# First norm left to the projections, and the convolution passes written out, in a two-layer audio tower

## The chip, the cores and the metric

The kernel runs on one core of one Trainium2 chip. The metric is the device time of one execution in microseconds (us). Before the change the median of three runs is 1769.48 us, from 1765.82 to 1770.78. The engines are TensorE (PE; its weight loads stand apart as PEld), VectorE (DVE), ScalarE (ACT), GpSimd (POOL) and SyncE (SP), which issues most transfers. A name with a q (SPq, PEq) is the engine's own queue of instructions.

## What is computed

The reference takes 64 sequences of 256 frames with 23 features through five stages. This change touches the end of the first and the second:

```python
# tdnn: five frames side by side -> 252 tokens of 128 features a sequence
y = relu(einsum('blf,of->blo', patches, W) + b)
y = (y - mean(y)) * rsqrt(var(y) + eps) * gamma + beta      # batch norm: h
# attention of layer 0, on the layer norm of h (mean and variance over the 128 features)
x = einsum('btw,wvs->btvs', X, W_proj)                      # 4 projections
y = x[..., 0]
for i in range(3):                                          # causal, by FFT in the reference
    y = irfft(rfft(y) * Ff[None, :, :, i]) * x[..., i + 1]
```

After it come a mixture of experts in which the experts choose tokens, a retention layer and a second mixture in which tokens choose one expert. All of it is float32.

## The kernel before

The stages run one behind the other, each in a block of its own with a barrier at its end. A sequence has 252 tokens, taken as two halves of 126 (HALF). Four halves, that is two sequences, are a quad (QT = 4, 504 tokens), and there are 32 quads (NQ).

`tdnn` leaves `fm`, all tokens with features on the partitions, before the batch norm, and in `bn` its scale and bias. The filters of the convolutions go to DRAM as `filt_dram`.

`first_norm` (L262) runs over the quads with rings of four buffers, in a staggered order that a helper (L94) writes out as a head, a hardware loop and a tail. For each quad ScalarE applies the batch norm to `hn` (L330), TensorE transposes four tiles to `p_h` (L310), ScalarE copies them to `ht`, with tokens on the partitions (L336), and SP stores `ht` to DRAM (L299). VectorE takes statistics (L364) and aggregates them (L368), GpSimd adds eps (L354) and raises to the power -0.5 (L355), VectorE subtracts the mean and scales (L375), TensorE transposes back (L317) and ScalarE copies the result over `fm` (L341). ScalarE's order in a step is copy to tokens of quad n-1, batch norm of quad n, copy to features of quad n-4.

`convolutions` (L382) makes two passes (PASSES) over 64 of the 128 channels each, in a hardware loop on TensorE, ScalarE and VectorE; the code for SP and GpSimd is written out for both passes. A pass has two parts. First come the projections: 64 banks of PSUM (`p_p`, a ring of four), 32 with the tiles of `fm` as they are and 32 with the tokens reversed (`rev`). A bank takes four matmuls (L483, two instructions each) against `w_proj`, whose half for the pass SP loads. VectorE makes reversed tiles 0 and 2, GpSimd 1 and 3 (L449); ScalarE copies each bank into `x_buf` (L519). Then come 48 steps of the convolutions: a step takes a filter block in `toep`, a ring of three, of which SP loads two parts (L467, L469), ScalarE raises the lower part to the upper partitions (L522) and GpSimd lowers the other (L551). TensorE multiplies (L503, L504) and VectorE multiplies by the next projection (L576, and L582 in the last third). The loads of a block wait until the convolution three steps back has used it. Pass 1 begins with GpSimd storing the result of pass 0 (L531).

The lines that order ScalarE's and VectorE's part of a pass:

```python
with act.Fori(0, PASSES) as g:
    for n, (o, q) in enumerate(banks()):   # 64 bank copies
        ...
    for m in range(STEPS):                 # 48 raised filter blocks
```

Of the kernel before, what the change touches and what calls it, by code (L numbers as in the profile page):

```python
# [21 lines left out]
ALU = mybir.AluOpType  # L22
# [239 lines left out]
def first_norm(nc, k, d, ident, bn, fm, w_proj, h0_dram):  # L262


    ctx = ExitStack()
    with ctx:
        U = 4
        hn = k.sb(ctx, "hn", [F, U, QN])
        ht = k.sb(ctx, "ht", [HALF, U, QF])
        xn = k.sb(ctx, "xn", [HALF, U, QF])  # L270
        lst = k.sb(ctx, "lst", [HALF, U, QT, 6])
        lmv = k.sb(ctx, "lmv", [HALF, U, QT, 2])
        lve = k.sb(ctx, "lve", [HALF, U, QT])
        lrs = k.sb(ctx, "lrs", [HALF, U, QT])
        nhalf = k.sb(ctx, "nhalf_b", [HALF, QT])
        p_h = [k.ps(ctx, f"p_h{u}") for u in range(U)]
        p_x = [k.ps(ctx, f"p_x{u}") for u in range(U)]

        hn_ready = k.sem("hn_ready")
        w_in = k.sem("w_in_b")  # L280
        h_done = k.sem("h_done")
# [3 lines left out]
        rstd_done = k.sem("rstd_done_b")  # L285
        pool_step = k.sem("pool_step_b")
        dve_step = k.sem("dve_step_b")
        xn_ready = k.sem("xn_ready")
        xt_done = k.sem("xt_done")
        fm_copied = k.sem("fm_copied")  # L290
        block = ctx.enter_context(nc.Block())

        @block.sync
        def _(sp):
            sp.dma_start(w_proj[:, :, :], d["w_proj"][:, 0, :, :]).then_inc(w_in, 16)
# [6 lines left out]
            sp.wait_ge(w_in, 16)  # L302

        @block.tensor
        def _(pe):
            def to_tokens(n, u, i):
# [6 lines left out]
            def to_features(n, u, i):  # L313
                pe.wait_ge(xn_ready, n + 1)
                pe.wait_ge(fm_copied, n + 1)
                for j in range(QT):
                    m = pe.transpose(p_x[u][:, j * HALF:(j + 1) * HALF], xn[:, u, j * F:(j + 1) * F],  # L317
                                     ident[0:HALF, 0:HALF])
                m.then_inc(xt_done, 1)

            staggered(pe, U, ((0, to_tokens), (3, to_features)))

        @block.scalar
        def _(act):
            act.sem_inc(ht_copied, U)
            for u in range(U):
                act.sem_inc(h0_out[u], 16)

            def batch_norm(n, u, i):
                act.activation(hn[:, u, :], fm[:, bass.ds(n * QN, QN)], ACT.Identity,  # L330
                               bias=bn[:, 1:2], scale=bn[:, 0:1]).then_inc(hn_ready, 1)

            def copy_tokens(n, u, i):
                act.wait_ge(h_done, n + 1)
                act.wait_ge(h0_out[u], i * 16 + 16)
                act.activation(ht[:, u, :], p_h[u][0:HALF, :], ACT.Copy).then_inc(ht_copied, 1)  # L336

            def copy_features(n, u, i):
                act.wait_ge(xt_done, n + 1)
                apart(act)  # L340
                act.activation(fm[:, bass.ds(n * QN, QN)], p_x[u][:, 0:QN], ACT.Copy).then_inc(fm_copied, 1)  # L341

            staggered(act, U, ((1, copy_tokens), (0, batch_norm), (4, copy_features)))

        @block.gpsimd
        def _(pool):
            ch = Chain(pool, pool_step)
            ch.link(pool.memset(nhalf[:, :], -0.5))
            with pool.Fori(0, NQ // U) as i:
                for u in range(U):  # L350
                    pool.wait_ge(var_done, i * U + u + 1)
                    apart(pool)
                    pc = Chain(pool, pool_step, i, U, 1 + u)
                    pc.link(pool.tensor_scalar(lve[:, u, :], lmv[:, u, :, 1], EPS, None, ALU.add))  # L354
                    pool.tensor_tensor(out=lrs[:, u, :], in0=lve[:, u, :], in1=nhalf[:, :], op=ALU.pow).then_inc(rstd_done, 1)  # L355

        @block.vector
        def _(dve):
            dve.sem_inc(fm_copied, U)

            def token_stats(n, u, i):
# [4 lines left out]
                apart(dve)  # L366
                for j in range(QT):
                    m = dve.bn_aggr(lmv[:, u, j, :], lst[:, u, j, :])  # L368
                m.then_inc(var_done, 1)

            def normed(n, u, i):
                dve.wait_ge(fm_copied, n + 1)
                dve.wait_ge(rstd_done, n + 1)
                for j in range(QT):
                    m = dve.tensor_scalar(xn[:, u, j * F:(j + 1) * F], ht[:, u, j * F:(j + 1) * F],  # L375
                                          lmv[:, u, j, 0:1], lrs[:, u, j:j + 1], ALU.subtract, ALU.mult)
                m.then_inc(xn_ready, 1)

            staggered(dve, U, ((1, token_stats), (2, normed)))


def convolutions(nc, k, d, fm, w_proj, filt_dram, att_dram):  # L382
# [13 lines left out]
    with ctx:  # L396
# [7 lines left out]
        rev = k.sb(ctx, "rev", [F, QT, HALF])  # L404
# [34 lines left out]
        def reverse(eng, g, q, j):  # L439
# [9 lines left out]
            eng.tensor_copy(rev[:, j, :], fm[:, at:at + HALF][:, ::-1]).then_inc(rev_ready[j % 2], 1)  # L449

        @block.sync
        def _(sp):
            for g in range(PASSES):
                for m in range(STEPS):
                    s, c = m // NW, (m % NW) * QC
                    kind, first = ((0, 1), (1, 0), (0, 1))[s]
                    if g + 1 < PASSES and m == STEPS // 2:
                        sp.wait_ge(proj_copied, (g + 1) * BANKS + 4)
                        sp.dma_start(w_proj[:, :, :], d["w_proj"][:, g + 1, :, :]).then_inc(w_in, 16)
# [10 lines left out]
            sp.wait_ge(w_in, 16 * PASSES)  # L470
# [37 lines left out]
        def _(act):  # L508
            act.sem_inc(proj_copied, 4)
            with act.Fori(0, PASSES) as g:  # L510
                for n, (o, q) in enumerate(banks()):
                    if n == 0:
                        act.wait_ge(prod_done, g * STEPS + 4)
                    if n == BANKS // 2:
                        act.wait_ge(att_stored, g * STORES + 1)
                    act.wait_ge(proj_done, g * BANKS + n + 1)
                    dst = x[:, o, :, :, :].rearrange("t h p (c b) -> t h (p c) b", b=B)[:, :, :, 2 * q:2 * q + 2]
                    src = p_p[n % 4][0:HALF, :].rearrange("t (b h k) -> t h k b", b=2, h=2)
                    act.activation(dst, src, ACT.Copy).then_inc(proj_copied, 1)  # L519
# [40 lines left out]
        def _(dve):  # L560
            dve.memset(x_buf[:, 0:B], 0.0).then_inc(zeros_set, 1)
            dve.sem_inc(prod_done, 4)
            dve.sem_inc(w_in, 16)
            with dve.Fori(0, PASSES) as g:
                for q in range(NQ):
                    for j in (0, 2):
                        reverse(dve, g, q, j)
# [1347 lines left out]
def audio_tower(nc, d, out):  # L1915
    top = ExitStack()
    with top:
# [9 lines left out]
        with front:  # L1927
            fm = k.sb(front, "fm", [F, TOK])
            w_proj = k.sb(front, "w_proj", [F, 2, 2 * WIDE])
            early = ExitStack()  # L1930
            with early:
                ident = k.sb(early, "ident_e", [128, 128])
                tdnn(nc, k, d, ident, small, bn, fm, filt_dram)
                first_norm(nc, k, d, ident, bn, fm, w_proj, h0_dram)
            convolutions(nc, k, d, fm, w_proj, filt_dram, att_dram)
# [29 lines left out]
def constants():  # L1965
# [20 lines left out]
            "first_row": np.repeat(L * np.arange(B, dtype=np.float32), EP)[None, :],  # L1986
            "kk": np.arange(NK, dtype=np.float32).reshape(NK, 1)}
# [45 lines left out]
```

## Time and profile before

| | us |
|---|---|
| median of three runs | 1769.48 |
| profiled execution | 1765.4 |
| its span, first to last instruction | 1763.6 |
| TensorE busy | 1541.0 (87%) |
| VectorE busy | 938.8 (53%) |
| ScalarE busy | 825.6 (47%) |
| GpSimd busy | 775.9 (44%) |
| first norm | 55.2 to 143.3 |
| projections, pass 0 and pass 1 | 143.3 to 205.1 and 300.4 to 362.4 |
| convolutions, pass 0 and pass 1 | 206.5 to 295.7 and 363.8 to 453.4 |

Busy times of an engine are the union of its instructions. An instruction may overlap the one before it on its engine, so its mean time is more than what it adds. The granted clock is TensorE's, 1.00 for 2.4 GHz and 0.50 for 1.2 GHz. What stands in square brackets at the end of a timeline row is idle time of the engine ahead of the instruction, and what ended it.

### The profile page before, as it was taken

How to read it: one execution, taken by the hardware profiler on the slowest of the kernel's cores; microseconds unless marked ns; L12 is line 12 of the kernel's file. 1: busy time of each engine (PE TensorE's matmuls, PEld its weight loads, DVE VectorE, ACT ScalarE, POOL GpSimd, SP SyncE). 2: the span in 40 equal slices, each digit the busy share in tenths (PEclk: the TensorE clock that was granted, in tenths of full speed). 3: DMA queues.
4: the chain of work that ended last, by engine and by line, in shares of the span. 5: the costliest groups of instructions: out<-in, count | busy, mean ns of one | idle time of the engine just before them, and what ended most of it. 6: DMA issues, size and time to landing. Idle time of an engine off the chain costs nothing. (4 is left out here: it accounts for less than half of the span.)

```text
span 1763.6 us, 43023 instructions
## 1 busy us (share of the span) xinstructions
PE 1541.0 (87%) x13365; PEld 1239.7 (70%) x13366; DVE 938.8 (53%) x2944; ACT 825.6 (47%) x1586; POOL 775.9 (44%) x1190
## 2 busy tenths in 40 slices
PE   8679998999276579999999879999999972999999
PEld 5468998999265447787788745555655542999998
DVE  4781434234278824455555647777777772333333
ACT  7675533643175333333333145766766641444443
POOL 0351432333254467766666322565555565212111
PEclk9558999999665589999999989999999995999999
DMA  6331164246696421111111030111111112333332
GB/s 169 110 100 41 49 176 140 91 118 177 191 260 184 140 74 53 51 46 47 46 47 43 1 121 20 48 40 36 44 41 41 36 48 75 99 103 101 102 101 93
DMA packets 156333, 154.40 MB, mean 88 GB/s; under 512 B 35258, under 2 KB 141356, under 8 KB 155688
## 3 DMA queue, kind: packets, MB, share of 16 engines
q1 hardware_dynamic: 139304, 119.32, 23.0%
q0 software_dynamic: 16896, 33.33, 6.7%
q8 instruction: 81, 1.33, 0.3%
q14 instruction: 52, 0.43, 0.1%
HBM read 99.63 MB, written 52.93 MB: 87 GB/s over the span
## 5 line engine op out<-in xcount | busy, mean ns | idle before, releaser
L943 POOL DMA_INDIRECT xs_f<-xn_dram,rows x240 | 228.5, 952 | 112.9 <-issue 68.2
L1869 ACT ACTIVATE hid_i<-p_ui,b1e 128x256 f32<-128x256 f32 x280 | 117.6, 471 | 178.3 <-PE p_ui L1822 176.7
L1607 DVE TENSOR_TENSOR probs_g<-p_sc,decay 126x1008 f32<-126x1008 f32 x128 | 153.7, 1200 | 62.6 <-PE p_sc L1374 61.3
L1563 POOL DMA_INDIRECT xs_dram<-xs,idx x128 | 129.1, 1009 | 84.3 <-DVE idx L1675 44.7
L503 PE MATMUL p_c<-x_buf,toep 126*126 126x128 f32 x768 | 149.2, 276 | 8.2 <-ACT toep L522 5.6
L1068 ACT ACTIVATE hid<-p,b 128x512 f32<-128x512 f32 x128 | 88.0, 687 | 126.3 <-PE p L999 125.2
L504 PE MATMUL p_c<-x_buf,toep 126*126 126x128 f32 x768 | 147.1, 273 | 0.0
L1833 PE MATMUL p_yi<-w,hid_i 128*128 x1120 | 138.8, 277 | 1.4 <-issue 0.8
L1822 PE MATMUL p_ui<-xt_i,w1e 128*128 128x256 f32 x560 | 134.1, 383 | 1.3 <-issue 1.3
L1833 PEld LDWEIGHTS p_yi<-w,hid_i 128*128 128x128 f32 x1120 | 130.4, 192 | 5.4 <-issue 4.1
L1010 PEld LDWEIGHTS p<-w,hid 128*64 128x64 f32 x2048 | 111.1, 137 | 23.6 <-ACT hid L1068 17.4
L1023 PE MATMUL p_of<-y_f,back 128*126 128x128 f32 x1024 | 120.1, 276 | 6.0 <-DVE h L1110 3.3
L503 PEld LDWEIGHTS p_c<-x_buf,toep 126*126 126x126 f32 x768 | 114.7, 189 | 11.0 <-issue 5.7
L999 PE MATMUL p<-xg,w 128*128 128x512 f32 x256 | 117.2, 601 | 5.5 <-ACT xg L1058 3.8
L1023 PEld LDWEIGHTS p_of<-y_f,back 128*126 128x126 f32 x1024 | 116.5, 191 | 7.6 <-issue 4.6
L1010 PE MATMUL p<-w,hid 128*64 128x128 f32 x2048 | 118.9, 274 | 0.0
L504 PEld LDWEIGHTS p_c<-x_buf,toep 126*126 126x126 f32 x768 | 114.8, 189 | 0.0
L522 ACT ACTIVATE toep<-toep 64x504 f32<-64x504 f32 x96 | 59.3, 621 | 116.9 <-DMA toep<-filt_dram 116.8
L551 POOL COPY toep<-toep 64x504 f32<-64x504 f32 x96 | 57.9, 606 | 122.2 <-DMA toep<-filt_dram 121.9
L1822 PEld LDWEIGHTS p_ui<-xt_i,w1e 128*128 128x128 f32 x560 | 102.1, 192 | 13.1 <-issue 1.9
L1799 POOL COPY b1e<-b 128x4 f32 x70 | 13.1, 188 | 218.3 <-ACT hid_i L1869 211.7
L519 ACT ACTIVATE x_buf<-p_p 126x512 f32<-126x512 f32 x128 | 79.0, 617 | 53.7 <-PE p_p L483 53.7
(236 smaller groups left out, 3183.8 us busy)
## 6 DMA issues: line engine op xcount, KB each, us to landing
toep<-filt_dram SPq DMA_DIRECT2D x192, 158.0 KB, 3.2
xs_i<-xs_dram SPq DMA_DIRECT2D x70, 128.0 KB, 2.0
h_i<-h_dram SPq DMA_DIRECT2D x70, 128.0 KB, 2.0
out<-res SPq DMA_DIRECT2D x70, 128.0 KB, 1.7
h_dram<-ht SPq DMA_DIRECT2D x32, 252.0 KB
att_dram<-x_buf POOLq DMA_DIRECT2D x16, 504.0 KB, 8.5
h<-h_dram SPq DMA_DIRECT2D x16, 504.0 KB
att<-att_dram SPq DMA_DIRECT2D x64, 126.0 KB
```

The source lines that it names most:

```text
L503: pe.matmul(to, near, x[:, o, :, p, ch * B:(ch + 1) * B], start=True, stop=False)
L504: m = pe.matmul(to, far, x_blocks[:, 0:y0 + 1:y0, :], start=False, stop=True)
L943: pool.indirect_dma_start(xs[:, c % 2, b, :], None, xn_dram[:, :], bass.IndirectOffsetOnAxis(ap=rows[:, p, b * EP + c:b * EP + c + 1], axi ...
L999: pe.matmul(p_1[(c * 4 + j) % 3][:, 0:G * SLOTS], w1[:, 2 * c + e, f * F:(f + 1) * F], xg[:, c % 2, :, e * SLOTS:(e + 1) * SLOTS], start=T ...
L1010: m = pe.matmul(p_2[half][e * SLOTS:(e + 1) * SLOTS, b * F:(b + 1) * F], hid[:, c % 2, e, f, half * G // 2 + b, :], w2[:, 2 * c + e, f, :] ...
L1023: m = pe.matmul(p_o[0:HALF, (b * 2 + half) * F:(b * 2 + half + 1) * F], back[:, c % 2, b, e, half * HALF:(half + 1) * HALF], y[:, p, e, 2 ...
L1068: act.activation(hid[:, c % 2, e, f, :, :], p_1[(c * 4 + j) % 3][:, 0:G * SLOTS].rearrange("f (b s) -> f b s", b=G), ACT.Gelu, bias=b1[:, ...
L1563: pool.indirect_dma_start(xs_dram[:, :], bass.IndirectOffsetOnAxis(ap=idx[:, w, j:j + 1], axis=0), xs[:, w, j * F:(j + 1) * F], None).then ...
L1607: dve.tensor_tensor(probs[:, n % 2, :, :].rearrange("t (r p) x -> t r (p x)", p=2), p_s[0:HALF, :, 0:2 * HALF], decay[:, :, :].rearrange(" ...
L1822: m = pe.matmul(p_u[u][c // 2][:, c % 2 * RB:(c % 2 + 1) * RB], w1e[:, u, c * F:(c + 1) * F], xt[:, u, :], start=True, stop=True)
L1833: m = pe.matmul(p_y[u][:, r * F:(r + 1) * F], hid[:, u, c, r * 128:(r + 1) * 128], w2[:, bass.ds(e * (CH * F) + c * F, F)], start=(c == 0) ...
L1869: m = act.activation(hid[:, u, c, :], p_u[u][c // 2][:, c % 2 * RB:(c % 2 + 1) * RB], ACT.Relu, bias=b1e[:, u, c:c + 1])
```

## The change

The norm over the features is no longer applied to the tokens. Its mean is taken out of the weights: a matmul with `center` (identity less 1/128) gives the centred weights of both passes in `p_w`, which ScalarE copies to `w_proj` and `w_next`. Its scale is applied where the projections leave PSUM: `scale[:, 0]` for tokens in order and, by a matmul with a reversed identity (`turn`), `scale[:, 1]` for reversed ones. The batch norm now works in place in `fm`. The transposes back, VectorE's subtract-and-scale and the copies to features go; GpSimd raises four quads at once. ScalarE runs the norm of quad n ahead of the copy of quad n-2.

In the convolutions the loop over the passes is written out on all engines. VectorE copies the banks, with the multiplication by the scale, in place of ScalarE; ScalarE makes reversed tiles 0 and 2 in place of VectorE. `rev` has no memory of its own but lies in the last of the three filter blocks, so SP waits for the projections before it loads the third block of a pass. The weights of pass 1 come from `w_next` on ScalarE, not from DRAM.

```diff
+            w_raw, center and turn are loaded in place of w_proj
+            for n in range(NQ):                                    # TensorE
                 pe.wait_ge(hn_ready, n + 1)
                 pe.wait_ge(ht_copied, n + 1)
                 for j in range(QT):
-                    m = pe.transpose(p_h[u][0:HALF, j * F:(j + 1) * F], hn[:, u, j * HALF:(j + 1) * HALF], ident[:, :])
+                    at = n * QN + j * HALF
+                    m = pe.transpose(p_h[n % U][0:HALF, j * F:(j + 1) * F], fm[:, at:at + HALF], ident[:, :])
                 m.then_inc(h_done, 1)
-            staggered(pe, U, ((0, to_tokens), (3, to_features)))
+            pe.wait_ge(w_in, 48)
+            pe.matmul(p_w[:, :], center[:, :], w_raw[:, :], start=True, stop=True).then_inc(w_centered, 1)
+            pe.wait_ge(rstd_done, NQ // U)
+            pe.matmul(p_t[0:HALF, 0:NT], turn[:, :], scale[:, 0, :], start=True, stop=True).then_inc(turned, 1)
...
-            staggered(act, U, ((1, copy_tokens), (0, batch_norm), (4, copy_features)))
+            def copy_tokens(n):
+                u = n % U
+                act.wait_ge(h_done, n + 1)
+                act.wait_ge(h0_out[u], n // U * 16 + 16)
+                since(act, var_done, n + 1 - U)
+                act.activation(ht[:, u, :], p_h[u][0:HALF, :], ACT.Copy).then_inc(ht_copied, 1)
+            for n in range(NQ + 2):
+                if n < NQ:
+                    batch_norm(n)
+                if n > 1:
+                    copy_tokens(n - 2)
+            act.wait_ge(w_centered, 1)
+            (copies of p_w to w_proj and w_next)
...
+            for i in range(NQ // U):                               # GpSimd
+                pool.wait_ge(var_done, (i + 1) * U)
+                at = slice(i * U * QT, (i + 1) * U * QT)
+                since(pool, rstd_done, i)
+                ch.link(pool.tensor_scalar(lve[:, :], lmv[:, at, 1], EPS, None, ALU.add))
+                pool.tensor_tensor(out=scale[:, 0, at], in0=lve[:, :], in1=nhalf[:, :], op=ALU.pow).then_inc(rstd_done, 1)
...
+            for n in range(NQ):                                    # VectorE
                 dve.wait_ge(ht_copied, n + 1 + U)
+                since(dve, var_done, n + 1 - U)
                 (four bn_stats, then four bn_aggr)
-            staggered(dve, U, ((1, token_stats), (2, normed)))
+            dve.wait_ge(turned, 1)
+            dve.tensor_copy(scale[:, 1, :], p_t[0:HALF, 0:NT]).then_inc(dve_step, 1)
```

and in `convolutions`:

```diff
-        rev = k.sb(ctx, "rev", [F, QT, HALF])
+        rev = toep[:, TR - 1, :, :].rearrange("f c t -> f (c t)")[:, 0:QN].rearrange("f (j t) -> f j t", j=QT)
...
-                    if g + 1 < PASSES and m == STEPS // 2:
-                        sp.wait_ge(proj_copied, (g + 1) * BANKS + 4)
-                        sp.dma_start(w_proj[:, :, :], d["w_proj"][:, g + 1, :, :]).then_inc(w_in, 16)
+                    if m == TR - 1:
+                        sp.wait_ge(proj_done, (g + 1) * BANKS)
...
-            with pe.Fori(0, PASSES) as g:
-                pe.wait_ge(w_in, g * 16 + 16)
+            for g in range(PASSES):
+                pe.wait_ge(w_in, g + 1)
...
-            with act.Fori(0, PASSES) as g:
-                (the 64 bank copies)
+            for g in range(PASSES):
+                for q in range(NQ):
+                    for j in (0, 2):
+                        reverse(act, g, q, j)
                 for m in range(STEPS):
                     (raise block m)
+                    if m == TR:
+                        act.activation(w_proj[:, :, :].rearrange("f o k -> f (o k)"), w_next[:, :], ACT.Copy).then_inc(w_in, 1)
...
-            with dve.Fori(0, PASSES) as g:
-                (reversed tiles 0 and 2)
+            for g in range(PASSES):
+                for n, (o, q) in enumerate(banks()):
+                    (the waits that ScalarE had)
+                    dst = x[:, o, :, :, :].rearrange("t h p (c b) -> t h (p c) b", b=B)[:, :, :, 2 * q:2 * q + 2]
+                    src = p_p[n % 4][0:HALF, :].rearrange("t (b h k) -> t h k b", b=2, h=2)
+                    by = scale[:, 1 - o, q * QT:(q + 1) * QT].rearrange("t (b h) -> t h b", h=2)
+                    by = by.unsqueeze(2).to_broadcast([HALF, 2, 2 * WIDE, 2])
+                    dve.tensor_tensor(dst, src, by, ALU.mult).then_inc(proj_copied, 1)
```

## Rows read from the trace of the kernel before

**Rows 1.** Stretches: length, busy us (instructions) of PE, PEld, DVE, ACT, POOL, clock, DMA share, GB/s.
```profile
55.20:143.30 88.10, 63.08 (x256) 49.55 (x256) 72.31 (x385) 57.22 (x96) 44.76 (x64) 0.50 0.29 96
143.30:206.50 63.20, 61.76 (x512) 61.56 (x513) 14.52 (x64) 40.28 (x66) 20.52 (x67) 0.96 0.06 17
206.50:295.80 89.30, 86.52 (x768) 85.28 (x768) 38.05 (x63) 28.88 (x47) 27.26 (x45) 1.00 0.62 172
...
300.40:305.80 5.40, 5.40 (x27) 5.40 (x28) 0.00 (x0) 1.27 (x3) 0.00 (x0) 0.53 0.01 3
```

**Rows 2.** Timeline, first norm, one quad: start, length (us), engine, line, operation.
```profile
102.83 0.60 ACT L336 ACTIVATE ht<-p_h 126x512 f32<-126x512 f32 x1 [0.72 <-PE p_h L310]
...
103.32 0.80 ACT L330 ACTIVATE hn<-fm,bn 128x504 f32 x1
103.46 0.87 DVE L364 BATCH_NORM_STATS2 lst<-ht 126x6 f32<-126x128 f32 x4
104.02 0.58 ACT L341 ACTIVATE fm<-p_x 128x504 f32 x1
...
104.17 1.11 PE L310 MATMUL p_h<-ident_e,hn 128*126 128x128 f32 x4 [0.54 <-ACT hn L330]
...
104.73 1.09 DVE L375 TENSOR_SCALAR xn<-ht,lmv,lrs 126x128 f32<-126x128 f32 x4
```

**Rows 3.** Timeline, first batch norm; copies to tokens: ns min/median/max, first and last start.
```profile
55.19 0.81 ACT L330 ACTIVATE hn<-fm,bn 128x504 f32<-128x504 f32 x1 [4.33 <-PEq L139]
...
L336 ACT ACTIVATE ht<-p_h x32: 597/597/598, 57.2 to 135.8; 126x512 f32<-126x512 f32 x32
```

**Rows 4.** Timeline, end of the first norm and first projection.
```profile
137.40 0.38 DVE L368 BATCH_NORM_AGGREGATE lmv<-lst 126x2 f32<-126x6 f32 x4
...
138.39 1.04 POOL L355 TENSOR_TENSOR lrs<-lve,nhalf_b 126x4 f32<-126x4 f32 x1
...
141.91 0.59 ACT L341 ACTIVATE fm<-p_x 128x504 f32<-128x504 f32 x1 [1.28 <-PE p_x L317]
...
143.33 8.87 PE L483 MATMUL p_p<-w_proj,fm 128*126 128x128 f32 x56 [1.52 <-DVE x_buf L561]
```

**Rows 5.** Groups of GpSimd: count, busy us, mean ns, idle before; a wider power.
```profile
L964 POOL TENSOR_TENSOR lrs_h<-lve_h,nhalf_f 126x32 f32<-126x32 f32 x3 | 16.4, 5462 | 0.2
```

**Rows 6.** Timeline, VectorE in the next stage: statistics, and what follows their aggregation.
```profile
485.29 0.87 DVE L812 BATCH_NORM_STATS2 lst_d<-h 126x6 f32<-126x128 f32 x4
...
486.49 0.73 DVE L805 TENSOR_TENSOR h<-att,h 126x256 f32<-126x256 f32 x2
```

**Rows 7.** Timeline, pass change: TensorE, and ScalarE's third and fourth bank copies.
```profile
295.36 0.38 PE L504 MATMUL p_c<-x_buf,toep 126*126 126x128 f32 x2
300.39 5.87 PE L483 MATMUL p_p<-w_proj,fm 128*126 128x128 f32 x29 [4.65 <-issue]
...
305.75 0.62 ACT L519 ACTIVATE x_buf<-p_p 126x512 f32<-126x512 f32 x1 [0.94 <-PE p_p L483]
306.63 0.62 ACT L519 ACTIVATE x_buf<-p_p 126x512 f32<-126x512 f32 x1 [0.26 <-PE p_p L483]
```

**Rows 8.** Timeline, first convolution of pass 0; filter loads: count, KB, us to landing.
```profile
206.51 0.46 PE L503 MATMUL p_c<-x_buf,toep 126*126 126x128 f32 x2 [1.43 <-ACT toep L522]
...
toep<-filt_dram SPq DMA_DIRECT2D x192, 158.0 KB, 3.2
```

**Rows 9.** Groups, as in rows 5: bank copies, products, raised blocks, a short scaled copy.
```profile
L519 ACT ACTIVATE x_buf<-p_p 126x512 f32<-126x512 f32 x128 | 79.0, 617 | 53.7 <-PE p_p L483 53.7
L576 DVE TENSOR_TENSOR x_buf<-p_c,x_buf 126x512 f32<-126x512 f32 x64 | 44.3, 691 | 81.3 <-PE p_c L504 81.3
L582 DVE TENSOR_TENSOR x_buf<-p_c,x_buf 126x256 f32<-126x256 f32 x64 | 33.8, 606 | 26.4 <-PE p_c L504 26.4
L522 ACT ACTIVATE toep<-toep 64x504 f32<-64x504 f32 x96 | 59.3, 621 | 116.9 <-DMA toep<-filt_dram 116.8
L755 ACT ACTIVATE xn_d<-h,lbi_d,lrs_d 126x128 f32<-126x128 f32 x128 | 52.7, 482 | 78.7 <-POOL lbi_d L784 78.6
```

More of the change, by code:

```diff
@@ L259, in _, with first_norm @@
             ch.link(dve.tensor_tensor(bn[:, 1:2], small[:, 1:2], rs[:, 2:3], ALU.subtract))
-def first_norm(nc, k, d, ident, bn, fm, w_proj, h0_dram):
+def first_norm(nc, k, d, ident, bn, fm, w_proj, w_next, scale, h0_dram):
     ctx = ExitStack()
@@ L294, in _ @@
         def _(sp):
-            sp.dma_start(w_proj[:, :, :], d["w_proj"][:, 0, :, :]).then_inc(w_in, 16)
+            for name, to in (("w_proj", w_raw), ("center", center), ("turn", turn)):
+                sp.dma_start(to[:, :], d[name]).then_inc(w_in, 16)
             with sp.Fori(0, NQ // U) as i:
@@ L327, in _, with batch_norm @@
                 act.sem_inc(h0_out[u], 16)
[L329 to L333, printed above, removed]
+            def batch_norm(n):
+                part = fm[:, n * QN:(n + 1) * QN]
+                act.activation(part, part, ACT.Identity, bias=bn[:, 1:2], scale=bn[:, 0:1]).then_inc(hn_ready, 1)
+            def copy_tokens(n):
+                u = n % U
                 act.wait_ge(h_done, n + 1)
-                act.wait_ge(h0_out[u], i * 16 + 16)
+                act.wait_ge(h0_out[u], n // U * 16 + 16)
+                since(act, var_done, n + 1 - U)
                 act.activation(ht[:, u, :], p_h[u][0:HALF, :], ACT.Copy).then_inc(ht_copied, 1)
[L338 to L341, printed above, removed]
-            staggered(act, U, ((1, copy_tokens), (0, batch_norm), (4, copy_features)))
+            for n in range(NQ + 2):
[4 more added lines that the diff above has]
+            act.wait_ge(w_centered, 1)
+            act.activation(w_proj[:, :, :].rearrange("f o k -> f (o k)"), p_w[:, 0:4 * WIDE], ACT.Copy).then_inc(w_copied, 1)
+            act.activation(w_next[:, :], p_w[:, 4 * WIDE:8 * WIDE], ACT.Copy).then_inc(w_copied, 1)
         @block.gpsimd
@@ L348, in _ @@
             ch.link(pool.memset(nhalf[:, :], -0.5))
[L349 to L355, printed above, removed]
+            for i in range(NQ // U):
[4 more added lines that the diff above has]
+                pool.tensor_tensor(out=scale[:, 0, at], in0=lve[:, :], in1=nhalf[:, :], op=ALU.pow).then_inc(rstd_done, 1)
         @block.vector
         def _(dve):
-            dve.sem_inc(fm_copied, U)
-            def token_stats(n, u, i):
+            for n in range(NQ):
+                u = n % U
                 dve.wait_ge(ht_copied, n + 1 + U)
+                since(dve, var_done, n + 1 - U)
                 for j in range(QT):
@@ L365, in token_stats, with convolutions @@
                 Chain(dve, dve_step, n, 1).link(m)
-                apart(dve)
                 for j in range(QT):
-                    m = dve.bn_aggr(lmv[:, u, j, :], lst[:, u, j, :])
+                    m = dve.bn_aggr(lmv[:, n * QT + j, :], lst[:, u, j, :])
                 m.then_inc(var_done, 1)
[L371 to L377, printed above, removed]
-            staggered(dve, U, ((1, token_stats), (2, normed)))
-def convolutions(nc, k, d, fm, w_proj, filt_dram, att_dram):
+            dve.wait_ge(turned, 1)
+            dve.tensor_copy(scale[:, 1, :], p_t[0:HALF, 0:NT]).then_inc(dve_step, 1)
+def convolutions(nc, k, d, fm, w_proj, w_next, scale, filt_dram, att_dram):
     ctx = ExitStack()
@@ L448, in reverse @@
             at = (q * QT + j) * HALF
-            eng.tensor_copy(rev[:, j, :], fm[:, at:at + HALF][:, ::-1]).then_inc(rev_ready[j % 2], 1)
+            back = fm[:, at:at + HALF][:, ::-1]
+            m = eng.activation(rev[:, j, :], back, ACT.Copy) if j % 2 == 0 else eng.tensor_copy(rev[:, j, :], back)
+            m.then_inc(rev_ready[j % 2], 1)
         @block.sync
@@ L469, in _ @@
                     sp.dma_start(toep[SHIFT:128, m % TR, :, L:2 * L + SHIFT], rows(c + 2)).then_inc(high_in[m % TR], 16)
-            sp.wait_ge(w_in, 16 * PASSES)
         @block.tensor
@@ L1929, in audio_tower @@
             w_proj = k.sb(front, "w_proj", [F, 2, 2 * WIDE])
+            w_next = k.sb(front, "w_next", [F, 4 * WIDE])
+            scale = k.sb(front, "scale", [HALF, 2, NT])
             early = ExitStack()
@@ L1933, in audio_tower @@
                 tdnn(nc, k, d, ident, small, bn, fm, filt_dram)
-                first_norm(nc, k, d, ident, bn, fm, w_proj, h0_dram)
-            convolutions(nc, k, d, fm, w_proj, filt_dram, att_dram)
+                first_norm(nc, k, d, ident, bn, fm, w_proj, w_next, scale, h0_dram)
+            convolutions(nc, k, d, fm, w_proj, w_next, scale, filt_dram, att_dram)
         k.clear_sems()
```

55 lines of the change are left out of this document (21 added, 34 removed).

## The prediction

> **What bounds the kernel now.** The chain that ended last is read first and set aside: it shows only the closing mixture, which the edit does not touch. All that is edited ends before 455 us, so I read the stretches by engine next, then the timeline inside each. In the first norm (55.2 to 143.3 us) no engine is full: VectorE is busy for 72 of 88 us, TensorE for 63 at the lower of its two clock levels, 1.2 GHz (granted clock 0.50) [rows 1]. A quad (two samples, four tiles of 126 tokens) comes every 2.54 us: the first of its 32 copies to tokens starts at 57.2, the last at 135.8 [rows 3]. VectorE works through nearly all of that, and 1.09 us of it are the four subtract-and-scale operations, here from 104.73 [rows 2]. In the projections the roles are reversed: TensorE is busy for 61.8 of 63.2 us [rows 1], and the engine that empties its PSUM banks only follows. At the change from pass 0 to pass 1 TensorE stands still for 4.65 us with nothing named as releaser but "issue" [rows 7].
>
> **The first norm, per quad.** Removed: four subtract-and-scale operations on VectorE, 1.09 us per quad; four transposes back on TensorE; one ScalarE copy to features, 0.58 us [rows 2]. What stays:
> - VectorE: four statistics and four aggregations. In the next stage, where the same pair runs with constant semaphore counts and no extra no-op, the instruction behind it starts 1.20 us after the first statistic (485.29 to 486.49) [rows 6].
> - ScalarE: norm and copy to tokens. Instructions of it that wait for nothing overlap a little: the copy that starts at 102.83 lets the norm start at 103.32, and that one the next at 104.02 [rows 2]. So 0.49 + 0.70 = 1.19 us.
> - TensorE: four transposes, 1.11 us at 1.2 GHz [rows 2]. I expect it to stay at that level, where it is today with twice as many transposes.
> - The store of the tokens (252 KB a quad): the DMA engines are busy for 0.29 of 88.1 us, 0.80 us a quad [rows 1].
>
> Today ScalarE runs in lockstep with TensorE: its copy to tokens stands ahead of the next quad's norm and sits idle until the transposes are done, 0.72 us at 102.83 [rows 2]. With ScalarE norming two quads ahead the transposes have finished before it asks for them, and the three rings of four buffers leave room. So I take 1.25 us: 1.20 and 0.05 for the waits added in front of the copy (h_done, the store, var_done) and of the statistics (var_done). Behind the copy's wait on var_done the next norm is queued, and so TensorE; it asks for the quad four back and should never be last. Ends: 1.19 (nothing added) and 1.60 (0.80 + 0.60 of ScalarE end to end, 0.20 for waits).
>
> Start: norms 0, 1 and 2 go first, so copy 0 starts at 55.19 + 3 x 0.70 = 57.29 [rows 3], and its statistics 0.63 later [rows 2], at 57.92. The last aggregation ends at 57.92 + 31 x 1.25 + 1.29 = 97.96 (1.29: 1.20 and the tail of the last one).
>
> **The new tail.** GpSimd now raises 16 columns to a power at once, for four quads together. Four columns take 1.04 us [rows 4] and 32 take 5.46 [rows 5]: 0.158 us a column, so 2.93 us for 16. Seven of the eight are hidden (3.5 of every 5 us); the last is on the path. Today the power ends 1.65 us after the last aggregation (137.78 to 139.43), of which 0.61 is not the power: 3.54 us after. Then the turning matmul (two instructions at 1.2 GHz, an estimate of 0.7 us from the 1.11 of four transposes) and VectorE's copy of it (0.3): 102.5. The centring matmul and its two copies to w_proj and w_next fit beside the power; so do SP's three loads in place of one, ahead of the first store. From the last operation of the block to the first projection it is 0.83 us today (142.50 to 143.33) [rows 4]: 103.33, against 143.33. **Gain 40.0 us**; with the ends 41.9 and 29.1.
>
> **The pass change.** Today TensorE's last convolution ends at 295.74 and its first projection of pass 1 starts at 300.39 [rows 7]. The code is a loop whose body holds some 2,560 matmuls and weight loads (512 + 513 and 768 + 768 [rows 1]), and the gap stands exactly at the jump back. Then it runs at 1.2 GHz (granted clock 0.53 until 305.8 [rows 1]): the third bank is copied out from 305.75, 5.36 us after the start, where three banks at the 0.88 us of 2.4 GHz would be 2.64 [rows 7]. Written out, four banks of credit and weights that ScalarE copied at step 3 await it, and VectorE reaches the first bank copy 1.1 us after its last product; nothing else is late. 4.65 + 2.7, less 0.2: **gain 7.1 us**. Ends: 7.3, and 3.2 if a pause like that before the convolutions (1.43) remains and takes the clock with it.
>
> **The start of the convolutions, twice.** Today 1.43 us pass there: ScalarE copies the last bank, then raises the first filter block, and TensorE waits for that [rows 8]. After, VectorE copies the bank (0.69 for 0.617) while ScalarE has raised block 0 (0.62) behind its last reversal [rows 9]: 1.43 - 0.62 + 0.07 = 0.88, a gain of 0.55 each. Against it: the third filter block lies where the reversed tiles are, so SP holds its load, and all loads queued behind it, until the last projection. It lands 3.2 us after its issue [rows 8], the raise takes 0.62 [rows 9]: the first half is ready at 4.1 us, TensorE wants it at 0.88 + 2 x 1.80 = 4.48 (768 matmuls in 86.5 us [rows 1], 16 a step). The second half is as close (5.0 against 5.38). **Gain 1.1 us**; ends 1.2, and a loss of 4 if that block and those behind it are late by 2 to 3 us each time.
>
> **The projections.** The bank copies go from ScalarE (0.617 us) to VectorE, where the same amount from PSUM times another operand takes 0.691 [rows 9]. TensorE makes a bank in 0.88 us [rows 7], or 0.97 with reversed tiles (61.8 less 32 x 0.88 less 2.7 for the slow start of the next part leaves 30.9 for those 32 [rows 1]); four banks of credit hide the copy. New in it is the pattern: stores in runs of two elements, 256 bytes apart. VectorE's scattered product takes 0.606 us for half the elements, and a second one behind it adds 33.8/32 - 0.606 = 0.45 [rows 9]. At that rate a bank would be 0.90: a loss of 64 x 0.02 = 1.3 us in the plain half. I take 0. Reversals on ScalarE: between 0.16 us (a quarter of the 0.62 for 504 columns from SBUF to SBUF) and 0.48 (128 columns with scale and bias) each [rows 9], twice in 0.97 us, with some 0.7 us from the release of a tile to its next use. I take 0.3 and a cost of 0; even 0.48 just fits.
>
> A rule of the Trainium skill speaks against both moves: Advanced Engine Details and Errata, The Read-Write Bubble, calls ScalarE the engine closer to PSUM and VectorE the one closer to SBUF. The rows on the bank copy agree, by 0.07 us; by the rule, and were the copies on the path, the sum would lose 128 x 0.07 = 9.5 us. They are not on it.
>
> **Sum.** 40.0 + 7.1 + 1.1 = 48.2 us. The profiled execution took 1765.4 (span 1763.6): 1717. It lies 4 us under the median of the runs, 1769.5, from which I subtract: **1721 us**.
>
> **Rivals.**
> 1. ScalarE's waits do not hide, and a quad takes 1.60 us: 31 x 0.35 = 10.9 less, 1732. For it: the copy gets three waits where it has two, and each of the two engines, at 1.19 and 1.20, is late as soon as the other is. Against it: the copy at 104.02 has a wait of its own and still overlaps the norm ahead of it [rows 2]. Chance 0.17.
> 2. The third filter block is late, twice 2 to 3 us: 1727. The margin is 0.4 us. Chance 0.07.
> 3. The change doesn't do what it says: quads stay in lockstep at 2.54 us, because some ring is one short. 31 x 1.29 = 40 us less: 1761. Against it, each ring has four places and asks three or four back. Chance 0.04.
> 4. VectorE becomes the bound of the projections. If stores in runs of two cost what single ones do, and do not overlap, a bank is 2 x 0.606 = 1.21 us: 128 x (1.21 - 0.925) = 36 less, 1758. Chance 0.04.
> 5. **Slower than before**: the same, and the reads cost as well. The source of the copy hops 1 KB in PSUM at every element. Priced like the scattered store (0.606 - 0.346 = 0.26 for 256, 0.52 for 512) a bank takes 1.73 us: 128 x 0.805 = 103 lost, 1824. It decides from 1.30 us a bank (0.925 + 48.2/128). The Trainium skill has that as a rule (Advanced Engine Details and Errata, Memory Cachelines: accesses that change the line each time pay a penalty, and PSUM's lines are two FP32 values). Against it stands ScalarE's copy with these very patterns, 0.617 us, where its plain one takes 0.597 [rows 3, 9]. Chance 0.03.
>
> **How the numbers follow.** My forecast has 0.65. A measurement of this kernel can tell about 0.3% (5 us) from no change. All cases but the fifth are faster by more than that; with a little left for what I don't see: faster 0.95, same 0.02, slower 0.03. The range reaches down by the better ends (50.4 us) and the spread of the runs to 1713, and up past rivals 1 and 2 to 1738, which leaves out about 0.15.
>
> **What would show it.** Copies to tokens every 1.2 to 1.3 us, VectorE without holes; the power 2.9 us long; the first projection near 103; no gap at the pass change and a granted clock of 1.0 through it; 0.9 us before each convolution block; bank copies of 0.7 to 0.9 us, every 0.88 or 0.97. Wrong would make it: copies to tokens that wait for var_done or a store, bank copies over 1 us, or TensorE waiting for the third filter block.

## The result, and the profile after

The kernel after takes 1720.98 us (median of 4 runs, 1720.81 to 1723.52), the kernel before 1769.68 beside it (4 runs): the ratio over all runs is 0.9732, with a 95% interval of 0.9715 to 0.9749 (the two medians alone give 0.9725). The forecast was 1721.

| us, in the profiled executions | before | after |
|---|---|---|
| execution, span | 1765.4, 1763.6 | 1721.1, 1719.3 |
| start to first norm | 55.19 | 55.57 |
| first norm to first projection | 88.14 | 45.80 |
| projections, pass 0 and pass 1 | 61.75, 62.01 | 62.32, 60.82 |
| wait ahead of the convolutions, each | 1.43 | 0.78 |
| convolutions, pass 0 and pass 1 | 89.2, 89.7 | 90.6, 90.4 |
| TensorE idle between the passes | 4.65 | 0 |
| rest | 1310.1 | 1312.4 |

The two profiled executions differ by 44.3 us, the medians by 48.7: the profiled execution of before lay 4 us under its median. The last stretch of the table, which the edit does not touch, is 2.3 us longer in this execution of after, and the convolutions are 2.0 longer. Over all the kernels below one convolution part took between 88.1 and 91.8 us and the last stretch between 1309.0 and 1314.5; the kernel before with one edit has 91.7 and 1314.5. So I read both as scatter.

The page's head, and the stretches of the kernel after (columns as in [rows 1]):

```profile
span 1719.3 us, 41566 instructions
...
PE 1508.9 (88%) x13241; PEld 1206.9 (70%) x13242; DVE 964.2 (56%) x2817; ACT 768.1 (45%) x1558; POOL 756.2 (44%) x1142
```

```profile
55.50:101.40 45.90, 27.85 (x133) 18.33 (x133) 37.15 (x258) 38.53 (x66) 25.55 (x16) 0.80 0.59 189
101.40:163.70 62.30, 62.29 (x512) 60.48 (x512) 43.62 (x63) 20.46 (x66) 19.07 (x65) 0.97 0.04 12
...
164.50:254.90 90.40, 86.83 (x769) 85.54 (x770) 38.03 (x62) 29.03 (x47) 27.77 (x46) 1.00 0.63 173
254.90:315.70 60.80, 60.62 (x514) 58.66 (x512) 44.67 (x65) 20.34 (x66) 25.38 (x73) 1.00 0.24 69
```

The first norm is half as long, with VectorE and ScalarE both busy for over 80% of it. In the projections VectorE is now busy three times as long as in [rows 1], ScalarE half as long, and TensorE as full as before.

One quad of the first norm (timeline; answers to [rows 2]):

```profile
80.00 0.66 ACT L336 ACTIVATE ht<-p_h 126x512 f32<-126x512 f32 x1
80.23 0.66 PE L314 MATMUL p_h<-ident_e,fm 128*126 128x128 f32 x4 [0.52 <-ACT fm L329]
80.43 0.38 DVE L368 BATCH_NORM_AGGREGATE lmv<-lst 126x2 f32<-126x6 f32 x4
80.48 0.88 ACT L329 ACTIVATE fm<-fm,bn 128x504 f32<-128x504 f32 x1
80.72 0.86 DVE L365 BATCH_NORM_STATS2 lst<-ht 126x6 f32<-126x128 f32 x4
81.18 0.67 ACT L336 ACTIVATE ht<-p_h 126x512 f32<-126x512 f32 x1
```

Copy, norm, copy on ScalarE, 1.18 us apart and with no idle time in brackets; statistics, aggregation, statistics on VectorE the same. Only TensorE waits, for the norm. In the whole stage ScalarE sits idle once ahead of a copy, the last one (0.35 us), when VectorE is behind anyway.

The end of the block (timeline; answers to [rows 4]):

```profile
95.75 0.38 DVE L368 BATCH_NORM_AGGREGATE lmv<-lst 126x2 f32<-126x6 f32 x4
96.22 0.26 POOL L355 TENSOR_SCALAR lve<-lmv 126x16 f32<-126x16 f32 x1 [1.43 <-DVE lmv L368]
96.56 2.93 POOL L356 TENSOR_TENSOR scale<-lve,nhalf_b 126x16 f32<-126x16 f32 x1
...
99.54 0.79 PE L319 MATMUL p_t<-scale,turn 126*126 126x128 f32 x2 [5.99 <-POOL scale L356]
100.37 0.29 DVE L371 COPY scale<-p_t 126x128 f32<-126x128 f32 x1 [4.24 <-PE p_t L319]
...
101.37 0.55 PE L476 MATMUL p_p<-w_proj,fm 128*126 128x128 f32 x1 [1.04 <-DVEq L552]
```

The first convolution of pass 0, and TensorE at the pass change (timeline; answers to [rows 7, 8]):

```profile
164.47 0.48 PE L496 MATMUL p_c<-x_buf,toep 126*126 126x128 f32 x2 [0.78 <-DVE x_buf L564]
...
254.65 0.38 PE L497 MATMUL p_c<-x_buf,toep 126*126 126x128 f32 x2
254.87 2.37 PE L476 MATMUL p_p<-w_proj,fm 128*126 128x128 f32 x20
```

The projection starts 0.22 us after the last pair of convolution matmuls, which is the pitch of such a pair: nothing is between them.

The bank copies and the reversals (by line: ns min/median/max, first and last start; answers to [rows 9]):

```profile
L564 DVE TENSOR_TENSOR x_buf<-p_p,scale x128: 691/693/694, 103.5 to 315.7; 126x512 f32<-126x512 f32 x128
...
L443 ACT ACTIVATE toep<-fm x128: 291/309/311, 117.6 to 314.6; 128x126 f32<-128x126 f32 x128
L443 POOL COPY toep<-fm x128: 286/292/295, 117.7 to 314.8; 128x126 f32<-128x126 f32 x128
```

### The profile page after: what moved, and what is told of

It reads as the page before. It is cut to its first block and busy times, and to the rows that moved or that the text cites. A ratio compares the mean times of both kernels' runs of the same rounds, so it can differ in the third digit from the quotient of the medians.

```text
span 1719.3 us, 41566 instructions
## 1 busy us (share of the span) xinstructions
PE 1508.9 (88%) x13241; PEld 1206.9 (70%) x13242; DVE 964.2 (56%) x2817; ACT 768.1 (45%) x1558; POOL 756.2 (44%) x1142
## 5 line engine op out<-in xcount | busy, mean ns | idle before, releaser
L508 ACT ACTIVATE toep<-toep 64x504 f32<-64x504 f32 x96 | 59.5, 622 | 118.2 <-DMA toep<-filt_dram 118.0
L564 DVE TENSOR_TENSOR x_buf<-p_p,scale 126x512 f32<-126x512 f32 x128 | 88.6, 692 | 34.9 <-PE p_p L476 34.9
```

The lines of the kernel that those rows point to most:

```text
L564: dve.tensor_tensor(dst, src, by, ALU.mult).then_inc(proj_copied, 1)
```

## The experiments

The theory is that of the prediction: the first norm ran in lockstep and now runs at the pace of two full engines; the jump back of TensorE's loop cost a pause and a slow start; the rest hides. Each experiment undoes or adds one part.

**The kernel after, once more,** beside those that follow.

> The changed kernel once more, beside the runs below: 1721 us by every theory. It fixes what a difference of the runs below is taken from.

1720.63 us (1717.47 to 1722.55, 5 runs) against 1766.71 of before: 0.9738 [0.9711, 0.9764]. Its first norm took 45.80 us again. The old order, one quad ahead, three statistics and the passes written out in the kernel before were measured beside 1769.39 of before, the eight tiles in the kernel before beside 1768.87. Between such groups the ratios are to be compared, not the times.

**ScalarE's old order.** The work that was taken away stays away; only the lead of ScalarE is undone.

```diff
-            for n in range(NQ + 2):
+            for n in range(NQ + 1):
+                if n > 0:
+                    copy_tokens(n - 1)
                 if n < NQ:
                     batch_norm(n)
-                if n > 1:
-                    copy_tokens(n - 2)
```

> The changed kernel with ScalarE's old order in the first norm: copy to tokens of quad n-1, then norm of quad n. Theory (two parts were needed, fewer operations and norming ahead): ScalarE waits for the transposes in every quad, which then lasts copy 0.60 + norm 0.80 less their overlap 0.11, + transposes 0.67 at 2.4 GHz or 1.11 at 1.2, + 0.15: 2.1 to 2.5 us, so the first norm is 31 x (0.9 to 1.3) = 28 to 40 us longer than with 1.18: 1749 to 1761 us. Rival (VectorE set the pace, so taking its operations away is all that counts): 1721 to 1724 us.

1759.53 us (1757.2 to 1762.19, 4 runs), 0.9951 [0.9935, 0.9966]. The quads come every 2.49 us, and the stage is 86.5 us long against 45.8. Its timeline:

```profile
82.05 0.60 ACT L336 ACTIVATE ht<-p_h 126x512 f32<-126x512 f32 x1 [1.20 <-PE p_h L314]
82.54 0.80 ACT L329 ACTIVATE fm<-fm,bn 128x504 f32<-128x504 f32 x1
82.67 0.87 DVE L365 BATCH_NORM_STATS2 lst<-ht 126x6 f32<-126x128 f32 x4 [1.21 <-ACT ht L336]
...
83.39 1.11 PE L314 MATMUL p_h<-ident_e,fm 128*126 128x128 f32 x4 [1.38 <-ACT fm L329]
...
84.54 0.60 ACT L336 ACTIVATE ht<-p_h 126x512 f32<-126x512 f32 x1 [1.20 <-PE p_h L314]
```

Norm, transposes and copy follow each other in a ring, and each engine waits for the next, though VectorE no longer subtracts and scales. So with the operations gone the order is worth some 40 us. As an estimate 14 of them (31 x 0.45) hang on the four transposes, which are part of the ring and take 1.11 us at 1.2 GHz here, 0.66 in the kernel after. The subtract-and-scale, the transposes back and the copy to features are worth 1.6 us by themselves (88.1 to 86.5): the ring alone, 2.49 us, is nearly as long as the quad before, 2.54 us. The other half, the new order with the old operations, was not run. VectorE would then still be busy for 72.31 us [rows 1], 2.26 a quad, so as an estimate the order alone could give no more than 31 x 0.28 = 9 us: the two parts need each other.

**One quad ahead.**

```diff
-            for n in range(NQ + 2):
+            for n in range(NQ + 1):
                 if n < NQ:
                     batch_norm(n)
-                if n > 1:
-                    copy_tokens(n - 2)
+                if n > 0:
+                    copy_tokens(n - 1)
```

> The changed kernel with ScalarE norming one quad ahead of its copy, not two. Theory (a copy asks for its quad 0.49 + 0.70 us after that quad's norm, the transposes end 0.03 + 0.67 us after it at 2.4 GHz or 1.14 at 1.2): no wait or hardly one, 1720 to 1723 us. Rival (two ahead are needed, each quad waits for some 0.3 to 0.5 us): 1730 to 1736 us.

1722.17 us (1719.85 to 1725.02), 0.9741 [0.9727, 0.9754]: no different from the kernel after. The stage is 47.05 us long, 1.25 more. Idle time stands ahead of two copies to tokens only, the first (0.51 us) and the last (0.71). The 1.25 us arise between them (timeline):

```profile
79.10 0.59 ACT L336 ACTIVATE ht<-p_h 126x512 f32<-126x512 f32 x1
...
79.25 2.09 PE L314 MATMUL p_h<-ident_e,fm 128*126 128x128 f32 x7 [0.20 <-ACT fm L329]
...
80.41 0.60 ACT L336 ACTIVATE ht<-p_h 126x512 f32<-126x512 f32 x1
...
81.60 0.59 ACT L336 ACTIVATE ht<-p_h 126x512 f32<-126x512 f32 x1
```

Here the granted clock is 0.50, and the copies come after 1.30 and 1.19 us in turn: four transposes take 1.11 us (those begun at 79.25 end at 80.36), and the copy at 80.41 starts behind them and behind the norm, without the usual overlap of 0.1 us. From 63.4 to 73.6 us the clock is 1.00, and they come every 1.18 us, as in the kernel after at either level. So the first quad of lead buys nearly everything, and the second hides the longer transposes at 1.2 GHz.

**Three statistics.**

```diff
-                for j in range(QT):
+                for j in range(QT - 1):
                     m = dve.bn_stats(...)
...
-                    m = dve.bn_aggr(..., lst[:, u, j, :])
+                    m = dve.bn_aggr(..., lst[:, u, min(j, QT - 2), :])
```

> The changed kernel with three statistics of a quad in place of four; the fourth tile takes the third's, so part of the norm is left out. VectorE's work per quad falls by 0.19 us to about 0.99. Theory (ScalarE, at 0.49 + 0.70 us, is as slow as VectorE): quads still come every 1.17 to 1.19 us, the time is the same within 1 us, 1720. Rival (VectorE alone sets the pace of 1.18): quads come every 1.0 us, 31 x 0.18 = 5.6 us less, 1715 us.

1718.92 us (1717.29 to 1724.41), 0.9726 [0.9709, 0.9743]: no different from the kernel after. The stage is 45.24 us instead of 45.80. The timeline:

```profile
80.17 0.66 ACT L336 ACTIVATE ht<-p_h 126x512 f32<-126x512 f32 x1
80.40 0.38 DVE L368 BATCH_NORM_AGGREGATE lmv<-lst 126x2 f32<-126x6 f32 x4
...
80.65 0.88 ACT L329 ACTIVATE fm<-fm,bn 128x504 f32<-128x504 f32 x1
80.87 0.68 DVE L365 BATCH_NORM_STATS2 lst<-ht 126x6 f32<-126x128 f32 x3
81.35 0.66 ACT L336 ACTIVATE ht<-p_h 126x512 f32<-126x512 f32 x1
```

VectorE now has a hole of some 0.1 us a quad, and the copies still come every 1.18 us: ScalarE bounds this stage as much as VectorE does.

**TensorE's passes as a loop again.**

```diff
-            for g in range(PASSES):
+            with pe.Fori(0, PASSES) as g:
                 pe.wait_ge(w_in, g + 1)
```

> The changed kernel, but TensorE's two passes are a hardware loop again. Theory (the jump back costs the pause, and the pause costs the clock): a gap of about 4.65 us with releaser issue at the pass change, then three banks at the lower clock level (2.7 us), so 1727 to 1729 us. Rival (the pause of before came from the hand-over of banks between ScalarE, VectorE and GpSimd): no gap, 1721 us.

1727.0 us (1724.81 to 1728.44), 0.9775 [0.9749, 0.9802], 6.4 more than the kernel after beside it. TensorE's timeline, and one stretch (columns as in [rows 1]):

```profile
254.77 0.38 PE L497 MATMUL p_c<-x_buf,toep 126*126 126x128 f32 x2
257.86 0.81 PE L476 MATMUL p_p<-w_proj,fm 128*126 128x128 f32 x5 [2.70 <-issue]
260.64 5.56 PE L476 MATMUL p_p<-w_proj,fm 128*126 128x128 f32 x37 [1.97 <-issue]
```

```profile
260.00:263.40 3.40, 2.76 (x14) 2.76 (x14) 0.91 (x2) 0.00 (x0) 0.00 (x0) 0.50 0.01 2
```

The pause is back, in two pieces that sum to 4.67 us, and so is the lower clock behind it. The projections of pass 1 take 64.37 us, 1.97 of them the second piece, against 60.82: the clock costs 1.6. With the pause that is 6.3, which accounts for the time.

**The kernel before, with TensorE's passes written out,** and nothing else.

```diff
-            with pe.Fori(0, PASSES) as g:
+            for g in range(PASSES):
                 pe.wait_ge(w_in, g * 16 + 16)
```

> The kernel before with only TensorE's two passes written out. Theory (the jump back is the whole pause): the gap of 4.65 us at the pass change goes and the clock stays up, 2.7 us more, so 7 us less than the kernel before, the ratio 0.996, and the first projection of pass 1 follows the last convolution at once. Rival (ScalarE's hand-over or its loop's own jump takes the place of the pause): a gap of over 1 us remains and less than 4 us are won.

1762.71 us (1760.44 to 1766.69, 6 runs), 0.9965 [0.9952, 0.9978]: 6.2 us by the ratio. TensorE's timeline:

```profile
296.75 0.38 PE L504 MATMUL p_c<-x_buf,toep 126*126 126x128 f32 x2
296.97 3.24 PE L483 MATMUL p_p<-w_proj,fm 128*126 128x128 f32 x28
```

No pause, a granted clock of 1.00 from 294 to 300 us, and 59.5 us of projections in pass 1 against 62.0. The part is worth the same in either kernel.

**Eight reversed tiles.** The third filter block has room for two sets of four.

```diff
-        rev = toep[:, TR - 1, :, :]...[:, 0:QN].rearrange("f (j t) -> f j t", j=QT)
+        rev = toep[:, TR - 1, :, :]...[:, 0:2 * QN].rearrange("f (j t) -> f j t", j=2 * QT)
...
-            if q == 0:
+            if q < 2:
...
-                eng.wait_ge(proj_done, g * BANKS + NQ + q)
+                eng.wait_ge(proj_done, g * BANKS + NQ + q - 1)
...
-                eng.wait_ge(rev_used, g * ((QT - 1) * NQ) + (QT - 1) * (q - 1) + j + 1)
+                eng.wait_ge(rev_used, g * ((QT - 1) * NQ) + (QT - 1) * (q - 2) + j + 1)
...
-            m = eng.activation(rev[:, j, :], back, ACT.Copy) if j % 2 == 0 else eng.tensor_copy(rev[:, j, :], back)
+            to = rev[:, q % 2 * QT + j, :]
+            m = eng.activation(to, back, ACT.Copy) if j % 2 == 0 else eng.tensor_copy(to, back)
...
-                        tile = fm[...] if o else rev[:, j, :]
+                        tile = fm[...] if o else rev[:, q % 2 * QT + j, :]
```

> The changed kernel with two sets of four reversed tiles in the third filter block, so that a tile is made while the one before it is still in use. Theory (in the half with reversed tiles a bank takes 1.01 us, not 0.97, because ScalarE's reversal of 0.31 us lengthens the way from a tile's release to its next use): banks of 0.88 us in that half too, 64 x 0.13 = 8 us less, 1713 us. Rival (it is the waits on four semaphores a bank in TensorE's own queue): banks of 0.95 to 1.0 us, 1717 to 1721 us.

1711.58 us (1709.42 to 1713.74), 0.9688 [0.9662, 0.9715]: 9.0 less than the kernel after beside it, and the fastest version here. VectorE's bank copies with reversed tiles, first in the kernel after, then with eight tiles (timelines):

```profile
150.64 0.69 DVE L564 TENSOR_TENSOR x_buf<-p_p,scale 126x512 f32<-126x512 f32 x1 [0.31 <-PE p_p L476]
...
151.05 0.75 ACT L443 ACTIVATE toep<-fm 128x126 f32<-128x126 f32 x2 [0.26 <-PE p_p L476]
...
151.65 0.69 DVE L564 TENSOR_TENSOR x_buf<-p_p,scale 126x512 f32<-126x512 f32 x1 [0.31 <-PE p_p L476]
```

```profile
150.91 0.69 DVE L565 TENSOR_TENSOR x_buf<-p_p,scale 126x512 f32<-126x512 f32 x1 [0.19 <-PE p_p L477]
151.78 0.69 DVE L565 TENSOR_TENSOR x_buf<-p_p,scale 126x512 f32<-126x512 f32 x1 [0.19 <-PE p_p L477]
```

A bank every 1.01 us becomes one every 0.88, TensorE's own pace; the projections take 58.1 and 56.5 us instead of 62.3 and 60.8. The ring of four tiles had held TensorE back: a tile is multiplied, freed, reversed anew and multiplied again. The starts of the single matmuls say whose tile it was. They are 0.11 us apart, but in the reversed half of the kernel after 0.16 and 0.18 us (medians) at the two of tile 0, which ScalarE makes; with eight tiles all are 0.11.

**The same in the kernel before.** VectorE makes tiles 0 and 2 here, as before the change; the tiles lie in the third filter block, and SP waits for the last projection.

```diff
-        rev = k.sb(ctx, "rev", [F, QT, HALF])
+        rev = toep[:, TR - 1, :, :]...[:, 0:2 * QN].rearrange("f (j t) -> f j t", j=2 * QT)
...
+                    if m == TR - 1:
+                        sp.wait_ge(proj_done, (g + 1) * BANKS)
...
             (waits and places as in the experiment above)
```

> The kernel before, with two sets of four reversed tiles, which lie in the third filter block as in the kernel after (so SP waits for the last projection before it loads that block); all else as before, VectorE making reversed tiles 0 and 2 in 0.23 us each. Theory: the ring of four reversed tiles held TensorE back already before the change, to 0.97 us a bank where 0.88 is its own pace; with eight tiles the reversed half runs at 0.88 in both passes, 32 x 0.09 x 2 = 5.8 us less, a ratio near 0.9967. The third block costs nothing, as in the kernel after. Rival: the 0.97 before the change came from something else (the copies of the banks by ScalarE, or the way the reversed tile is read), and only the kernel after is held by its ring: the bank stays at 0.97 and the time within 1 us of the kernel before. A third: the loads behind the third block come late without the other changes, and 2 to 6 us of the gain go into waits of TensorE for filter blocks.

1761.82 us (1759.31 to 1768.29, 10 runs), 0.9969 [0.9953, 0.9985]. ScalarE's bank copies with reversed tiles (timeline):

```profile
186.13 0.62 ACT L521 ACTIVATE x_buf<-p_p 126x512 f32<-126x512 f32 x1 [0.25 <-PE p_p L485]
187.01 0.62 ACT L521 ACTIVATE x_buf<-p_p 126x512 f32<-126x512 f32 x1 [0.26 <-PE p_p L485]
```

5.5 us less by the ratio, and 0.88 us a bank again, where the kernel before has 0.97. The ring of four was the limit before the change too; there the matmul starts are late at tiles 1 and 3 (0.17 and 0.14 us), which GpSimd makes. The tiles' new place and SP's wait cost nothing that shows.

**A shorter last power,** on top of the eight tiles: the last 16 columns as two times eight.

```diff
-            pe.wait_ge(rstd_done, NQ // U)
+            pe.wait_ge(rstd_done, NQ // U + 1)
...
-            for i in range(NQ // U):
-                pool.wait_ge(var_done, (i + 1) * U)
-                at = slice(i * U * QT, (i + 1) * U * QT)
+            ends = [*range(0, NQ + 1, U)]
+            ends.insert(-1, NQ - U // 2)
+            for i, (a, b) in enumerate(zip(ends, ends[1:])):
+                pool.wait_ge(var_done, b)
+                at = slice(a * QT, b * QT)
+                n = (b - a) * QT
...
                 (both operations on n columns)
```

> The same with two sets, and the last of GpSimd's eight powers split in two of 8 columns each. Theory (the last power is on the path to the first projection and costs 0.158 us a column): 8 x 0.158 = 1.3 us less than with two sets alone, so 1712 us, and the first projection at about 100.1 us in place of 101.4. Rival (something else, such as the stores or the centred weights, ends the block): the first projection stays at 101.4 us.

1711.3 us (1710.97 to 1713.73), 0.9688 [0.9661, 0.9714]: no difference from the eight tiles alone. The timeline shows why the expected size did not come:

```profile
95.64 1.67 POOL L359 TENSOR_TENSOR scale<-lve,nhalf_b 126x8 f32<-126x8 f32 x1
96.11 0.38 DVE L371 BATCH_NORM_AGGREGATE lmv<-lst 126x2 f32<-126x6 f32 x4
97.47 0.25 POOL L358 TENSOR_SCALAR lve<-lmv 126x8 f32<-126x8 f32 x1 [0.16 <-POOL scale L359]
97.80 1.67 POOL L359 TENSOR_TENSOR scale<-lve,nhalf_b 126x8 f32<-126x8 f32 x1
```

The last aggregation ends at 96.49, but GpSimd is still at the power of the eight columns before. The last power ends 2.98 us after the last aggregation, against 3.36 in the kernel after: 0.4 us won, too little to see in the time.

## Why the prediction was right or wrong

**The sum.** The forecast was taken from the median, and agrees with it. Against the profiled execution it asked for 48.2 us less, and the span fell by 44.3. The steps themselves sum to what was asked, 42.0 to the first projection, 5.4 at the pass change and in the projections, 1.3 ahead of the convolutions, 48.7; 4.3 us of that were lost again in stretches on which the argument had put nothing (convolutions 2.0, rest 2.3). Within the 48.7 two terms were off by some 2 us, in opposite directions. That they cancel, and that the median agrees with the forecast to within 1 us, is luck:

- *The first norm, 40.0.* The mechanism was right, and the run with the old order shows it. The term was mis-sized: the first projection starts at 101.37, where 103.33 was expected. The step that failed is the 1.25 us a quad. Statistics come every 1.18 us, and the 0.05 set aside for the added waits is not there: up to the last, ScalarE's copies were never idle for TensorE, a store or `var_done`. 31 x 0.07 = 2.2 us, and the first copy, 0.4 us later than expected, took some of it back.
- *TensorE's clock in this stage.* Wrong: it was to stay at 1.2 GHz, and it rose (below); four transposes took 0.66 us instead of 1.11. The time does not show it, since TensorE is not the bound.
- *The tail.* Right: 2.93 us for 16 columns as worked out, 3.36 from the last aggregation to the end of the power (3.54 expected), and 0.71 from VectorE's copy to the first projection (0.83).
- *The pass change, 7.1 us.* The mechanism is right, shown from both sides, and the size slightly high. In the kernel before with the passes written out the trace shows 4.65 for the pause and 2.5 for the clock (62.0 to 59.5); in the kernel after with the loop 4.67 and 1.6. The times say 6.2 and 6.4. In the kernel before with eight reversed tiles the pause was 3.14, so its length is not fixed. That pass 1 of the kernel after got only 1.2 us shorter is the doing of the reversals (under *Projections*). The Trainium skill (Runtime: NRT & Kernel Launch, Instruction fetch mechanics) says that a taken branch to a target outside the window of pages at hand has to fetch that page first. The traces agree in that the pause comes with the jump and goes with it, in both kernels; that it is the fetch, they do not show.
- *Ahead of the convolutions, 1.1 us.* Right: 0.78 instead of 1.43, twice 0.65. The third filter block was not late: in the first four steps of a pass TensorE has no wait for a filter block. The margin was worked out as 0.4 us with 4.1 us to the raised block, 0.3 more than its parts (3.2 + 0.62). In pass 0 the block is raised at 167.47, 3.8 us after the last projection, and TensorE's third step starts at 168.10.
- *Projections, cost 0.* Right for the bank copies: 693 ns, as VectorE's product with plain stores in [rows 9]. The step that failed is "even 0.48 just fits", the reversals. A bank with reversed tiles takes 1.01 us instead of 0.97, and 64 x 0.04 = 2.6 us are lost. (In pass 0 only 0.6 of 1.3 shows: its start at 1.2 GHz lasts 3.8 us instead of 5.1.) The 0.3 us assumed for one reversal was right (0.309), but VectorE's had taken 0.227 in the trace of before. The 0.7 us allowed from a tile's release to its next use were not there: the tile's own two matmuls take 0.38 us at full pace, which leaves 0.50 of a bank's 0.88, and the way takes 0.55 (tile 0 of the kernel after, 150.95 to 151.50, by the modelled ends of the matmuls). The runs with eight tiles show that this ring was full already. Before, GpSimd's tiles (0.294 us) held it and VectorE's did not; after, ScalarE's tile 0 does, by the matmul starts above. So the move of the reversals to ScalarE makes the 0.04; how much of it is the copy's length was not tried by itself, nor were four reversed tiles in memory of their own in the kernel after.

**The rivals.** Rival 1 (waits that do not hide) and 3 (lockstep remains) fall with the 1.18 us. Rival 2 falls with the third block. Rivals 4 and 5, stores in short runs and reads that hop in PSUM, fall with the 693 ns. Behind the hop stood a rule of the Trainium skill (Advanced Engine Details and Errata, Memory Cachelines), which names a penalty where each access falls in a different line (for SBUF) and slower matmuls for patterns that are not contiguous (for PSUM); the prediction applied it to VectorE's reads of PSUM. The measurement decides: 693 ns with the hop, 691 without.

## What to carry to other kernels

Where every engine of a stage has holes, look for a ring of waits before counting operations: here a changed order of two instructions on one engine was worth 40 us, and the operations removed with it next to nothing until the order was changed (nor, by the estimate above, would the order have brought much without them). When work moves to an engine that seems idle, compare its time for one piece with the old engine's, and ask whether the buffers behind it have any slack: a bank that takes longer with one kind of tile than with the other (0.97 against 0.88) had already said that they had none. Doubling that ring brought 9.0 us in the kernel after and 5.5 in the kernel before.

## What was not expected of the hardware

TensorE's granted clock changes level inside the first norm (stretches of the kernel after, columns as in [rows 1]):

```profile
55.50:60.80 5.30, 4.31 (x19) 3.75 (x20) 2.44 (x17) 5.23 (x9) 0.00 (x0) 0.50 0.49 141
60.80:67.60 6.80, 3.95 (x26) 2.53 (x25) 6.59 (x46) 6.80 (x13) 3.22 (x2) 1.00 0.68 221
67.60:77.90 10.30, 9.40 (x36) 5.80 (x34) 10.03 (x72) 10.30 (x19) 6.84 (x6) 0.50 0.68 221
77.90:98.30 20.40, 9.36 (x54) 5.69 (x54) 17.68 (x125) 16.20 (x29) 14.30 (x9) 1.00 0.63 204
98.30:105.20 6.90, 4.62 (x20) 4.36 (x21) 1.14 (x4) 0.00 (x0) 1.19 (x1) 0.51 0.24 69
```

It is at 2.4 GHz twice, with the same work throughout. At 98.3 us it falls once more, while TensorE idles at the end of the block (93.5 to 99.5), so that the projections start at 1.2 GHz as they did before. In the profile of the kernel after once more it rose at 60.3, 70.5 and 94.4 us and fell at 67.1, 87.6 and 97.8, so what sets it inside the stage is not shown. With the old order of ScalarE it stayed at 0.50 through the whole stage. With two quads of lead the level does not decide the quad: the copies to tokens come every 1.175 us in the stretch at 1.2 GHz from 67.1 to 77.7 us, and before and after it. With one quad of lead it does (1.18 us at 2.4 GHz, 1.25 on average at 1.2).

The pause at the jump back came as one piece of 4.65 us, as two of 2.70 and 1.97, and as one of 3.14, in three kernels with the same loop on TensorE.
